# A second buffer for the transposed input tile and for the squares, in a layer of attention and feed-forward

## What was changed

`xt_sb` becomes two buffers of one tile each, taken in turn. The load of a tile waits for TensorE's reads of the tile before last, where it waited for TensorE and VectorE at the end of the last tile. `scrb` becomes two buffers for the squares, so that square `dc` waits for the matmul of square `dc-2`; the projections go on using its first half. The cosine, sine and first float loads wait for the end of VectorE's work of the last tile. To make room, `attn_sb`, which stage A doesn't use, is allocated after stage A's tensors are released.

```diff
-    attn_sb = es.enter_context(nc.sbuf_tensor("attn_sb", [128, NPAIR * TOK], BF16, side="right"))
...
-    xt_sb = sbA("xt_sb", (128, NDC * TW), BF16)
+    xt_sb = sbA("xt_sb", (128, 2 * NDC * TW), BF16)
...
-    scrb = sbA("scrb", (128, TW), BF16)
+    scrb = sbA("scrb", (128, 2 * TW), BF16)
...
-        wx = [state["prev_tile_pe"], state["prev_tile_ve"], state.get("dbg_xn")]
+        tpar = tt % 2
+        xb = 8192 * tpar
+        wx = [state["xt_free"].get(tpar), state.get("dbg_xn")]
         tok_xq = {}
         for qq in range(4):
...
+                out=xt_sb[:, xb + 2048 * qq:xb + 2048 * (qq + 1)],
+                in_=dr["x_t"][tt, :, 2048 * qq:2048 * (qq + 1)]))(tt, qq, xb),
+                waits=(wx if qq == 0 else []), inc=f"dxt{tpar}{qq}")
...
-            out=cos_sb[:, :], in_=dr["cos_t"][tt, :, :]))(tt), waits=wx, inc="dcos")
+            out=cos_sb[:, :], in_=dr["cos_t"][tt, :, :]))(tt),
+            waits=[state["rope_done"]], inc="dcos")
...
-            sqv = em.emit("scalar", (lambda xs: lambda s: s.activation(
-                scrb[:, :], xs, AF.Square))(xs),
-                waits=[tok_xq[dc // 4], prev_sq_mm], inc=S_SC)
...
+            sp = dc % 2
+            sqv[dc] = em.emit("scalar", (lambda xs, sp: lambda s: s.activation(
+                scrb[:, TW * sp:TW * (sp + 1)], xs, AF.Square))(xs, sp),
+                waits=[tok_xq[dc // 4], prev_sq_mm.get(dc - 2), state["scrb_war"].get(sp),
+                       state.get("scrb_pe") if dc < 2 else None], inc=S_SC)
+            prev_sq_mm[dc] = em.emit("tensor", (lambda dc, sp: lambda t: t.matmul(
+                pstat[32:33, :], ones_bf[:, 0:1], scrb[:, TW * sp:TW * (sp + 1)],
+                start=(dc == 0), stop=(dc == NDC - 1)))(dc, sp),
+                waits=[sqv[dc]], inc=S_PE)
...
+            w_xf = [xn_tok.get(dc - 2) or state["xn_prev"].get(NDC - 2 + dc)]
             tok_xf = em.emit("sync", (lambda tt, dc, xf: lambda s: s.dma_start(
                 out=xf, in_=dr["x_t"][tt, :, TW * dc:TW * (dc + 1)]))(tt, dc, xf),
-                waits=[xn_tok.get(dc - 2)], inc=f"dxf{par}")
+                waits=w_xf, inc=f"dxf{par}")
...
-        state["prev_tile_pe"] = em.tok(S_PE)
-        state["prev_tile_ve"] = em.tok(S_VE)
+        state["xt_free"][tpar] = em.tok(S_PE)
+        state["scrb_pe"] = em.tok(S_PE)
+        state["rope_done"] = em.tok(S_VE)
...
     esB = ExitStack()
+    attn_sb = es.enter_context(nc.sbuf_tensor("attn_sb", [128, NPAIR * TOK], BF16, side="right"))
```

More of the change, by code:

```diff
@@ L191, in build_nc @@
     pp = [pb[2][:, 0:512], pb[2][:, 512:1024], pb[3][:, 0:512], pb[3][:, 512:1024]]
-    state = dict(prev_tile_pe=None, prev_tile_ve=None, last_red=None,
-                 wk_use={}, wq_use={}, pp_free=[None] * 4,
-                 prev_stats_consumed=None, nk_i=0, nq_i=0)
+    state = dict(xt_free={}, rope_done=None, last_red=None,
+                 wk_use={}, wq_use={}, pp_free=[None] * 4, scrb_war={},
+                 prev_stats_consumed=None, nk_i=0, nq_i=0, xn_prev={})
     def A_tile(tt):
         own = tt < 2
-        wx = [state["prev_tile_pe"], state["prev_tile_ve"], state.get("dbg_xn")]
+        tpar = tt % 2
+        xb = 8192 * tpar
+        wx = [state["xt_free"].get(tpar), state.get("dbg_xn")]
         tok_xq = {}
         for qq in range(4):
[L202 to L205, removed]
+            tok_xq[qq] = em.emit("gpsimd", (lambda tt, qq, xb: lambda g: g.dma_start(
+                out=xt_sb[:, xb + 2048 * qq:xb + 2048 * (qq + 1)],
+                in_=dr["x_t"][tt, :, 2048 * qq:2048 * (qq + 1)]))(tt, qq, xb),
+                waits=(wx if qq == 0 else []), inc=f"dxt{tpar}{qq}")
         tok_x = tok_xq[3]
         tok_cos = em.emit("sync", (lambda tt: lambda s: s.dma_start(
-            out=cos_sb[:, :], in_=dr["cos_t"][tt, :, :]))(tt), waits=wx, inc="dcos")
+            out=cos_sb[:, :], in_=dr["cos_t"][tt, :, :]))(tt),
+            waits=[state["rope_done"]], inc="dcos")
         tok_sin = em.emit("sync", (lambda tt: lambda s: s.dma_start(
-            out=sin_sb[:, :], in_=dr["sin_t"][tt, :, :]))(tt), waits=wx, inc="dsin")
+            out=sin_sb[:, :], in_=dr["sin_t"][tt, :, :]))(tt),
+            waits=[state["rope_done"]], inc="dsin")
         for dc in range(NDC):
-            xs = xt_sb[:, TW * dc:TW * (dc + 1)]
+            xs = xt_sb[:, xb + TW * dc:xb + TW * (dc + 1)]
             w = [tok_xq[dc // 4]]
@@ L219, in A_tile @@
                 start=(dc == 0), stop=(dc == NDC - 1)))(xs, dc), waits=w)
-        prev_sq_mm = None
+        prev_sq_mm = {}
+        sqv = {}
         for dc in range(NDC):
-            xs = xt_sb[:, TW * dc:TW * (dc + 1)]
-            sqv = em.emit("scalar", (lambda xs: lambda s: s.activation(
-                scrb[:, :], xs, AF.Square))(xs),
-                waits=[tok_xq[dc // 4], prev_sq_mm], inc=S_SC)
[L226 to L230, removed]
+            xs = xt_sb[:, xb + TW * dc:xb + TW * (dc + 1)]
+            sp = dc % 2
[7 more added lines that the diff above has]
+                waits=[sqv[dc]], inc=S_PE)
+        stats_mm = prev_sq_mm[NDC - 1]
         mu_ap = muown[0:1, TW * tt:TW * (tt + 1)] if own else stat[0:1, 0:TW]
@@ L266, in A_tile @@
                 waits=[tok_xf, bcast])
-            xn_tok[dc] = em.emit("vector", (lambda dc: lambda v: v.tensor_tensor(
-                xt_sb[:, TW * dc:TW * (dc + 1)], scrf[:, 0:TW], prb[:, :], ALU.mult))(dc),
-                waits=[stats_mm])
+            xn_tok[dc] = em.emit("vector", (lambda dc, xb: lambda v: v.tensor_tensor(
+                xt_sb[:, xb + TW * dc:xb + TW * (dc + 1)], scrf[:, 0:TW], prb[:, :],
+                ALU.mult))(dc, xb), waits=[stats_mm])
+        state["xn_prev"] = xn_tok
         state["prev_stats_consumed"] = t3
@@ L272, in A_tile @@
             state["dbg_xn"] = em.emit("gpsimd", lambda g: g.dma_start(
-                out=dbg["d_xn"][:, :], in_=xt_sb[:, :]),
+                out=dbg["d_xn"][:, :], in_=xt_sb[:, 0:NDC * TW]),
                 waits=[xn_tok[NDC - 1]], inc="ddbg")
@@ L284, in proj_oc @@
                     w += [state["pp_free"][par]]
-                mtk = em.emit("tensor", (lambda ppj, wbuf, dc: lambda t: t.matmul(
+                mtk = em.emit("tensor", (lambda ppj, wbuf, dc, xb: lambda t: t.matmul(
                     ppj[:, :], wbuf[:, 128 * dc:128 * (dc + 1)],
-                    xt_sb[:, TW * dc:TW * (dc + 1)],
-                    start=(dc == 0), stop=(dc == NDC - 1)))(ppj, wbuf, dc),
+                    xt_sb[:, xb + TW * dc:xb + TW * (dc + 1)],
+                    start=(dc == 0), stop=(dc == NDC - 1)))(ppj, wbuf, dc, xb),
                     waits=w, inc=(S_PE if dc == NDC - 1 else None))
             ev1 = em.emit("scalar", (lambda ppj, oc, b_sb: lambda s: s.activation(
-                scrb[:, :], ppj[:, :], AF.Identity, bias=b_sb[:, oc:oc + 1]))(ppj, oc, b_sb),
+                scrb[:, 0:TW], ppj[:, :], AF.Identity, bias=b_sb[:, oc:oc + 1]))(ppj, oc, b_sb),
                 waits=[mtk, tok_consts, em.tok(S_VE), em.tok(S_SC)], inc=S_SC)
+            state["scrb_war"][0] = ev1
             rtk = em.emit("tensor", (lambda prot, par: lambda t: t.matmul(
-                prot[:, :], rot_sb[:, :], scrb[:, :], start=True, stop=True))(prot, par),
+                prot[:, :], rot_sb[:, :], scrb[:, 0:TW], start=True, stop=True))(prot, par),
                 waits=[ev1, tok_consts, state["pp_free"][2 + par]], inc=S_PE)
             r1 = em.emit("vector", lambda v: v.tensor_tensor(
-                scrf[:, 0:TW], scrb[:, :], cos_sb[:, :], ALU.mult),
+                scrf[:, 0:TW], scrb[:, 0:TW], cos_sb[:, :], ALU.mult),
                 waits=[tok_cos, ev1])
@@ L306, in proj_oc @@
             sq = em.emit("vector", (lambda tgt_all, off: lambda v: v.tensor_tensor(
-                scrb[:, :], tgt_all[:, off:off + TW], tgt_all[:, off:off + TW],
+                scrb[:, 0:TW], tgt_all[:, off:off + TW], tgt_all[:, off:off + TW],
                 ALU.mult))(tgt_all, off), waits=[rtk])
+            state["scrb_war"][0] = sq
             nm = em.emit("tensor", lambda t: t.matmul(
-                pnorm[0:1, :], ones_bf[:, 0:1], scrb[:, :], start=True, stop=True),
+                pnorm[0:1, :], ones_bf[:, 0:1], scrb[:, 0:TW], start=True, stop=True),
                 waits=[sq, state["last_red"]], inc=S_PE)
@@ L334, in A_tile @@
                     w += [state["pp_free"][par]]
-                mtk = em.emit("tensor", (lambda ppj, dc, sub: lambda t: t.matmul(
-                    ppj[:, :], xt_sb[:, TW * dc + 128 * sub: TW * dc + 128 * sub + 128],
+                mtk = em.emit("tensor", (lambda ppj, dc, sub, xb: lambda t: t.matmul(
+                    ppj[:, :], xt_sb[:, xb + TW * dc + 128 * sub: xb + TW * dc + 128 * sub + 128],
                     wv_sb[:, TW * dc:TW * (dc + 1)],
-                    start=(dc == 0), stop=False))(ppj, dc, sub), waits=w)
+                    start=(dc == 0), stop=False))(ppj, dc, sub, xb), waits=w)
```

## The computation

```python
xn = layernorm(x)                      # x: 2 x 4096 x 2048, over the last axis, no scale or shift
Q, K, V = xn@Wq.T+bq, xn@Wk.T+bk, xn@Wv.T+bv     # 32 query heads, 8 key/value heads, of 64
Q, K = rope(Q, K)
w = softmax(Q @ K.T / sqrt(64))        # each K, V head serves 4 query heads
attn = (w @ V) @ Wo.T + bo
ffn  = (silu(xn @ w_gate.T) * (xn @ w_up.T)) @ w_down.T     # hidden size 8192
return x + attn + ffn
```

## Baseline

| what | value |
|---|---|
| time, median of 2 runs | 4960.99 us (4959.98 to 4962.0) |
| time of the profiled execution | 4959.98 us |
| its span, slowest core (5) | 4958.4 us |
| spans of the eight cores | 4910.2 to 4958.4 us |
| mean granted clock of TensorE, as a share of full | 0.858 (core 5) |
| busy: TensorE matmul, ScalarE, VectorE | 71%, 27%, 18% |
| last projection of stage A begins | 1423.4 us |
| busiest sources on the chain of waits within stage A (0 to 1400 us) | K and Q projections 20.2%, x load 11.2%, float x loads 10.8% |

### Profiler output for the unedited kernel

One profiled execution on the slowest core, in us unless ns is written; L12 is line 12 of the kernel. 1 busy time (PEld: TensorE's weight loads), 2 busy tenths in 40 slices (PEclk: granted clock), 3 DMA queues, 4 the chain that ended last, 5 costly groups with the idle time before them and its releaser, 6 DMA issues.

```text
span 4958.4 us, 36731 instructions; the slowest of 8 cores (4910.2 to 4958.4 us)
## 1 busy us (share of the span) xinstructions
PE 3529.3 (71%) x13898; PEld 1218.6 (25%) x13898; DVE 902.1 (18%) x1009; ACT 1327.8 (27%) x1612; POOL 224.4 (5%) x428
## 2 busy tenths in 40 slices
PE   3646544444477777777667677757999995999999
PEld 0212111111121111111111111113444442444444
DVE  2323233322211111111211111112000002000000
ACT  1010011111135555555555555540000000000000
POOL 0000000000000000000000000001111000111000
PEclk9867765666689989889888888988999997999999
DMA  4232422332200000000000000027999886999987
GB/s 92 46 63 59 71 50 62 72 72 64 64 17 0 1 0 0 0 0 0 0 0 0 0 0 0 0 42 135 152 153 157 153 155 133 153 152 151 157 162 151
DMA packets 95338, 340.09 MB, mean 69 GB/s; under 512 B 10784, under 2 KB 10816, under 8 KB 90688
## 3 DMA queue, kind: packets, MB, share of 16 engines
q0 software_dynamic: 60608, 274.81, 33.0%
q1 hardware_dynamic: 34560, 62.93, 4.4%
HBM read 604.07 MB, written 8.39 MB: 124 GB/s over the span
## 4 chain that ended last, share of the span: by engine, by line
PE 46%; ACT 23%; DMA 14%; DVE 12%; issue 4%; POOL 0%; DVEq 0%; ACTq 0%; SPq 0%; POOLq 0%
ACT pta L441 11%; ACT ptb L441 10%; PE pb L595 9%; PE pb L585 9%; PE pb L426 7%; DMA wo_sb<-wo_t 6%; PE pb L285 6%; PE pb L632 5%; DMA xt_sb<-x_t 3%; DMA xf_sb<-x_t 3%; PE pb L335 2%; DVE rz_sb L491 2%; DVE rz_sb L493 2%; PE pb L627 2%; PE pb L226 2%
## 5 line engine op out<-in xcount | busy, mean ns | idle before, releaser
L441 ACT ACTIVATE pta<-pb,negb_sb 128x1024 bf16<-128x1024 f32 x512 | 570.5, 1114 | 784.4 <-PE pb L426 784.4
L441 ACT ACTIVATE ptb<-pb,negb_sb 128x1024 bf16<-128x1024 f32 x512 | 566.8, 1107 | 0.0
L426 PE MATMUL pb<-qt_all,kt_all 64*128 64x512 bf16 x2048 | 329.2, 396 | 326.1 <-ACT ptb L441 282.0
L585 PE MATMUL pb<-xt,wg_sb 128*128 128x512 bf16 x2048 | 474.1, 382 | 93.1 <-DVE xt L566 93.1
L595 PE MATMUL pb<-xt,wu_sb 128*128 128x512 bf16 x2048 | 466.7, 381 | 0.0
L632 PE MATMUL pb<-gated,wd_sb 128*128 128x512 bf16 x2048 | 447.2, 379 | 0.0
L466 PE MATMUL pb<-ptb,v_all 128*64 128x512 bf16 x1024 | 420.7, 411 | 0.0
L601 ACT ACTIVATE silu_sb<-pb 128x512 bf16<-128x512 f32 x128 | 76.5, 597 | 1184.1 <-PE pb L585 1184.0
L473 PE MATMUL pb<-ptb,ones_bf 128*1 128x512 bf16 x1024 | 391.8, 383 | 0.0
L491 DVE RECIPROCAL rz_sb<-pb 1x1024 f32<-1x1024 f32 x16 | 104.8, 6552 | 1536.5 <-PE pb L473 1536.5
L285 PE MATMUL pb<-xt_sb,wk_sb 128*128 128x512 bf16 x512 | 204.5, 531 | 204.7 <-DVE xt_sb L267 204.7
(11 more groups left out here) (98 smaller groups left out, 1943.6 us busy)
## 6 DMA issues: line engine op xcount, KB each, us to landing
wg_sb<-wg_t POOLq DMA_DIRECT2D x128, 512.0 KB, 6.4
wu_sb<-wu_t POOLq DMA_DIRECT2D x128, 512.0 KB, 6.4
wd_sb<-wd_t POOLq DMA_DIRECT2D x32, 2048.0 KB, 16.4
xf_sb<-x_t SPq DMA_DIRECT2D x128, 256.0 KB, 2.6
xt_sb<-x_t POOLq DMA_DIRECT2D x32, 512.0 KB, 14.5
wk_sb<-wk_t POOLq DMA_DIRECT2D x32, 512.0 KB, 12.5
wq_sb<-wq_t POOLq DMA_DIRECT2D x32, 512.0 KB, 6.0
wo_sb<-wo_t POOLq DMA_DIRECT2D x32, 512.0 KB, 19.5
```

The source lines that it names most:

```text
L426: last = em.emit("tensor", (lambda p, j, c, h, base, ps: lambda t: t.matmul(ps[:, 512 * h:512 * (h + 1)], kt_all[base:base + 64, 4096 * p ...
L441: "scalar", (lambda par, ps, pt: lambda s: s.activation(pt[:, TOK * par:TOK * (par + 1)], ps[:, :], AF.Exp, bias=negb_sb[:, :], scale=0.12 ...
L585: mg = em.emit("tensor", (lambda par, dc: lambda t: t.matmul(pg[par][:, :], wg_sb[:, 2048 * par + 128 * dc:2048 * par + 128 * (dc + 1)], x ...
```

## Timing with the edit

The kernel now needs 4.3% less time.

| | before | after |
|---|---|---|
| time of the profiled execution, us | 4959.98 | 4741.41 |
| its span, slowest core, us | 4958.4 (core 5) | 4739.9 (core 2) |
| spans of the eight cores, us | 4910.2 to 4958.4 | 4707.7 to 4739.9 |
| first score matmul of stage B in the slowest core (stage A is over), us | 1426.6 | 1214.7 |
| from there to the end, us | 3531.8 | 3525.2 |

The ratio of the times is 0.9569, with a 95% interval of 0.954 to 0.9598: on 4961 us the change saves 214 us and gives 4747 us. Executions in which one die ran at a lower granted clock than the other came up with both kernels and are left out of the ratio. Of the 218.5 us between the two spans, 211.9 us (1426.6 - 1214.7) lie in stage A, where the change was made; the rest of the kernel differs by 6.6 us between these two cores.

The account below looks back on a forecast made before the run. A serial chain was taken to bound each tile boundary: 42.8 to 18.4 us at seven boundaries gives 171 us, tile 0 another 12, 183 in all, against 5 to 15 us lost; 4785 us predicted, range 4745 to 4830.

Parts of the forecast that it names:

- About 19 us of waiting leave each of seven boundaries: Boundaries between token tiles: a second x buffer lets the load go out during the projections, removing about 19 us each.
- The second scratch buffer makes the square chain as fast as ScalarE: about 0.73 us a step: Squares at a tile boundary: ScalarE no longer idles 0.83 us per square; a step falls from 1.46 to 0.73 us.
- 16 sums at 0.47 us, 7.5 us: TensorE's sums opening a boundary: 7.5 us, two squares done meanwhile, within a boundary of 18.4 us instead of 42.8.
- Against it I set some 5 to 15 us: Projections: x's 2 MB beside a tile's last weight load, priced at 12.5 us against 9.7 available, costs 5 to 15 us.
- The way in which it might have lost, an early load that falls on the float loads: Normalisation: float loads take 6.4 us, not 2.6; 243 us added, about 5030 us; slower by over 2% at 0.01.

## Review

### Why the prediction was right, and where it was off

The prediction was 4785 us with a range of 4745 to 4830; 4747 us came out, close to its lower end. The direction held, and so did the mechanism of the load; of the squares the price came out nearly as said, for another reason. The gain was 214 us where 176 had been forecast.

- **Main cause.** The kernel gained 214 us because, between two tiles, the chain from the last projection matmul to the last statistics matmul shrank from 42.8 to 13.8 us at the boundary of tiles 2 and 3: the wait for x is gone, and two squares share the round trip to TensorE that one made alone. In the mean of the eight cores the seven boundaries together fell from 302.1 to 107.6 us, and the first tile, whose load stays exposed, gave another 11.4 us: 206 us of the 208.5 us by which the stage of normalisation and projections is shorter. Each half alone showed its share: with the second x tile and one scratch buffer the kernel took 0.9745 of the time before (126 us saved), with the second scratch buffer and x loaded at the end of the last tile 0.9803 (98 us, a part of which came from a shorter load of x, as it seems because cosine, sine and float loads no longer ran beside it).
- **"About 19 us of waiting leave each of seven boundaries"**: right. The load is issued 40 us ahead, behind the second K projection, and no sum waits for x after the first tile: the waits of TensorE's sums for x fell from 135.7 us in 32 to 30.0 us in 4, one for each quarter of tile 0.
- **"The second scratch buffer makes the square chain as fast as ScalarE: about 0.73 us a step"**: the number is nearly right, the reason is not. ScalarE can start a square about 0.52 us behind another (two in 1.15 us, of 0.63 us each). The chain still goes at the pace of the round trip from a square over its matmul to the next square in the same buffer: 1.25 us at the granted clock of 1.00 and 1.46 us at 0.50, with one buffer and with two. Two buffers carry two squares through it, so a step takes 0.62 and 0.73 us, and 0.73 came out because it is half of 1.46. A third buffer might bring the step towards 0.52 us, an estimate of some 3 us a tile from 14 x 0.2 us; no run here has one.
- **"16 sums at 0.47 us, 7.5 us"**: this is the term that was most mis-sized. The price was read from a row in which TensorE had just stood idle for 9.53 us and was granted the lower clock. Without the wait it arrives from matmuls at a granted clock of 1.00, and 16 sums take 3.5 us, 4.0 less. The squares gave 0.6 us more, since the first of them still run at that clock. So the boundary takes 13.8 us rather than 18.4, 4.6 us seven times, 32 of the 38 us that the forecast lacked; most of the other 6 are the loss that the forecast set against the gain and that did not come. The two half-changes show that this goes with the wait: sums in fours at 1.86 us where the load was exposed, 13 in 2.97 us where it was early. "TensorE: Matmul & The Clock Gate" of the Trainium skill, section "Wait — 56ns, not 53.3ns?", gives start-to-start times of 426.7 ns at the lower clock and 215.7 ns at the higher for 512 columns; the trace agrees, with (1.87 - 0.58) / 3 = 0.43 us between sums before and (2.97 - 0.38) / 12 = 0.216 us after.
- **"Against it I set some 5 to 15 us"**, since x runs beside the last weight load of a tile: nothing of it came. In the mean of the eight cores normalisation and projections together take 974.2 us where they took 976.7. The price was misread: 12.5 us is the median of two groups, 16 weight loads issued right behind x that took 17.8 to 34.5 us and were not needed until the normalisation, and 16 others that took 5.0 to 7.2. Now the last weight load of a tile stands in front of x; at the boundary of tiles 2 and 3 it is issued 0.5 us ahead of x and lands 6.6 us later, within the 9.65 us from one K projection to the next.
- **The way in which it might have lost, an early load that falls on the float loads**: real, but smaller than feared, and avoided here by the place in the queue. With x issued at the start of the normalisation the kernel took 0.9689 of the time before instead of 0.9569: 60 us lost, since the first float load on the chain of waits in a tile then took 8.9 us in place of 2.6. The Trainium skill, "Trainium Kernel Development and Optimization", section "Key Constraints", says that transfers issued from different engines' queues run on the same 16 DMA engines and interleave; this run agrees, with x issued by GpSimd and the floats by SyncE.

### What to carry to other kernels

When a change takes away a wait of TensorE, price the matmuls behind it at the granted clock of the stretch that will then precede them, not by the row in which they stood behind the wait. A second buffer brings its gain only if the queue lets the load out early and into a stretch with little other traffic: here 60 of 214 us hung on four load instructions standing behind the projections' weights rather than in front of the float loads. A second buffer between two engines lets two items share one round trip, which is not the same as the faster engine's own pace: compare the step with the distance of two of its instructions that wait for nothing. Two buffers that cut the same serial chain can be priced one by one, and each checked by a kernel that keeps only the other, if that kernel keeps nothing else of the change.

### What was not expected of the hardware

With the second scratch buffer and x loaded at the end of the last tile, the same load of x, at the same place in GpSimd's queue, became faster: a quarter landed in 10.7 us in the median on core 3, against 14.5 us on core 5 before, and the chain of waits has 10.8 to 12.8 us for x in its later tiles against 15.9 to 19.2. The traces show one difference beside it: before, the cosine and sine loads and two float loads, 1 MB in all, were issued in the same microsecond as x (at the boundary of tiles 2 and 3 from 874.67 us on, x at 875.14), while here they were issued 14 to 15 us ahead of it (from 689.61 us on, x at 704.79), because the change lets them go when VectorE is done. That they held up x is likely but not shown alone: no run here moves only them.

The granted clock falls to 0.50 within the square chain of both kernels with an early x. With one scratch buffer this cost 0.2 us a square (1.25 to 1.46 us); with two it costs half of that (0.62 to 0.73 us), since two squares share the round trip that becomes longer.
